# Second attention: the output projection in split products, one raw buffer for its weights, the keys' scale on ScalarE

## The chip, the cores and the metric

One Trainium2 chip, eight of its NeuronCores, one batch element of 128 tokens on each; the cores don't talk to each other. Each core runs one program with five instruction streams: TensorE (PE in the profile, its weight loads PEld), VectorE (DVE), ScalarE (ACT), GpSimd (POOL) and the queue of SyncE (SP), which issues the large DMAs. The streams are written out by hand and meet only at semaphores. The metric is the device time of the slowest core in microseconds (us).

## The reference, cut to what matters

```python
x = x + attn(cond(x, L0_cond_weight, adapter), wq, wk, wv, wo)       # first attention, 32 heads of 16
q, k, v = x @ Wq.T, x @ Wk.T, x @ Wv.T                               # 32 query heads, 8 key heads, 128 wide
q, k = rope(rmsnorm(q) * q_norm_w), rope(rmsnorm(k) * k_norm_w)      # rmsnorm: one scale for a row and head
k_all, v_all = concat(k_cache[pages], k), concat(v_cache[pages], v)  # 512 cached keys and 128 new ones
p = softmax(mask(q @ k_all.T * SCALE))
o = concat(p @ v_all for 32 heads) @ Wo.T                            # Wo: 512 x 4096
x = x + o @ kernel + bias + lora(o)
```

All in float32. The output projection of a key head's group (4 query heads, 512 columns of Wo) is a product of 128 x 512 by 512 x 512; the eight groups' products are added up.

## The kernel before, in words

The first attention and the preparation take about the first 60 us. The second attention then runs in eight groups, one for each key head with its four query heads (GROUPS = 8, R2 = 4). A group i does scores (`scores2`), softmax (`max2`, `exp2`, `inverse2`, `norm2`), transposes of the probabilities (`p2T`, five chunks of 128 keys), products with the values (`pv`) and the output projection (`wo2`); during group i the projections of group i + 1 are made too (`proj`, rotary embedding `rope_q` and `rope_k`, `newton` for the inverse root of the mean square).

Float32 products are mostly made as three fp32r products: each operand x is split into a high part (a copy rounded to fp32r) and a low part (x minus the high part), and high by high, high by low and low by high are summed. The high part is made by ScalarE or VectorE, the low part by VectorE or GpSimd. The output projection `wo2_heads` (L1423 to L1431) does not do this: four float32 matmuls of 512 columns for a group, from `OT` (a copy that ScalarE makes in `o2_out`) and the raw weights `wo2_w`, of which there are two buffers. TensorE does it for group i - 1 within group i: after `cached_kT(i + 1)` and ahead of the transposes `q2T(i + 1)`. SyncE loads the weights of group i + 1 when `wo2(i - 1)` is through.

Order of the streams in a middle group, 1 to 6 (names as in the code):

- TensorE: scores2 0 to 3 (with the last pv of the group before), proj (512 columns for the queries, 256 for key and value), p2T 0 and 1, cached_kT, wo2(i - 1), q2T(i + 1), p2T 2, pv 0, p2T 3, pv 1, p2T 4, new_kT(i + 1), pv 2, pv 3. `p2T` of a head waits for its `norm2`.
- VectorE: max2 0 and 1, norm2 0, max2 2 and 3, norm2 1 to 3, rope_q(i + 1), rope_k, low parts of the probabilities 0 and 1 and of the cached keys, two high parts of a weight, accumulate(i - 1), `scale_k(i + 1)` (L623 to L631: the key times its inverse root), low parts.
- ScalarE: exp2 0 and 1, o2_out(i - 1), exp2 2 and 3, squares for the norms, high parts of probabilities, keys, weights, queries, and v_high(i + 1) at the end.
- GpSimd: two `split_weight` lows of group i + 1 (with two of them at the end of the iteration before: four in a row), split_v(i), rope_q(i + 1), rope_k(i + 1), newton(i + 1). After newton the next four lows start.
- SyncE: load_weight(i + 3) when GpSimd has made the lows of group i + 1, then the output weight of group i + 1.

In the last group TensorE makes `wo2(6)` in two halves around scores2(7, 3); group 7's own projection is made transposed from the raw weights (`wo2T_last`). Places 3 and 4 of the last group's probabilities have buffers of their own (`own_h`, `own_l`).

Of the kernel before, what the change touches and what calls it, by code (L numbers as in the profile page):

```python
# [14 lines left out]
P = 128  # L15
# [55 lines left out]
def build_program(nc, I, out):  # L71
    ctx = ExitStack()
    with ctx:
# [32 lines left out]
        wo2_w = [sb(f"wo2_w{k}", [P, R2, D]) for k in range(2)]  # L106
# [57 lines left out]
        own_h, own_l = s2("own_h", [P, KC - 3, D], R32), s2("own_l", [P, KC - 3, D], R32)  # L164
        OT = s2("OT", [P, R2 * P])
# [72 lines left out]
        def pT2_parts(i, c):  # L238

            if own_place(i, c):  # L240
                return own_h[:, c - PT_PLACES, :], own_l[:, c - PT_PLACES, :]
            return PT_h[(KC * i + c) % 3][:, :], PT_l[(KC * i + c) % 3][:, :]
# [13 lines left out]
        def output_weight_loaded(e, g):  # L256
            e.wait_ge(ev(f"ld_wo2_{g % 2}"), 16 * (g // 2 + 1))
# [8 lines left out]
        def sync_program(e):  # L266
# [10 lines left out]
            def load_output_weight(g):  # L277

                since(e, "pe_wo2", g - 1)
                e.dma_start(wo2_w[g % 2][:, :, :], I["w_o2"][g, :, :, :]).then_inc(ev(f"ld_wo2_{g % 2}"), 16)  # L280
# [17 lines left out]
            load_output_weight(0)  # L298
# [16 lines left out]
        def pool_program(e):  # L315
# [79 lines left out]

            def split_v(i):
# [18 lines left out]
            for i in range(GROUPS):  # L415
# [3 lines left out]
                if 0 < i < GROUPS - 1:  # L419
                    split_v(i)  # L420
                if i == 0:
# [18 lines left out]
        def vector_program(e):  # L440
# [182 lines left out]
            def scale_k(i):  # L623
                e.wait_ge(ev("po_rstd"), norm_count(i, KEY if i == 0 else ALL))
                if i == 0:
                    e.wait_ge(ev("dv_rotated"), 1)
                else:
                    e.wait_ge(ev("po_rope_k"), i)
# [19 lines left out]
            def cached_kT_low(i):  # L648
# [3 lines left out]
                    .then_inc(ev("dv_kt"), 1)  # L652

# [59 lines left out]
            def probabilities(i):  # L713
# [9 lines left out]
                max2(i, 3)  # L723
                inverse2(i, 2)
# [6 lines left out]
                norm2(i, 3)  # L731

            def first_group():
# [11 lines left out]
                scale_k(1)  # L745
# [5 lines left out]
            def middle_group(i):  # L751
# [11 lines left out]
                scale_k(i + 1)  # L763
# [56 lines left out]
            scale_k(0)  # L820
# [17 lines left out]
        def scalar_program(e):  # L838
# [91 lines left out]
            def rstd_guess(i, cols=ALL):  # L930
                e.wait_ge(ev("ac_ln"), norm_count(i, cols))
                since(e, "po_rstd", norm_count(i - 1) if i else 0)
                since(e, "dv_k_scale", i)
# [34 lines left out]

            def exp2(i, h):
# [6 lines left out]
            def pT2_high(i, c):  # L976
                n = KC * i + c
                e.wait_ge(ev("pe_pt"), n + 1)
                if not own_place(i, c):
# [3 lines left out]
            def o2_out(i):  # L983
                e.wait_ge(ev("pe_pv"), KC * (i + 1))
                since(e, "pe_wo2", i)
                e.activation(OT[:, :], b5, ACT.Copy).then_inc(ev("ac_o"), 1)
# [689 lines left out]
```

## Time and profile before

| | |
|---|---|
| median of 3 runs | 209.73 us (209.43 to 210.44) |
| profiled execution, its own time | 211.67 us |
| its span, slowest core (core 2) | 209.9 us (the eight: 206.6 to 209.9) |
| PE busy | 195.1 us, 93% |
| PEld | 153.8 us, 73% |
| DVE | 147.8 us, 70% |
| ACT | 119.2 us, 57% |
| POOL | 102.9 us, 49% |
| DMA | 33.19 MB, mean 158 GB/s |

The span is from the first to the last instruction of the core; the execution's own time lies 1.8 us above it. A busy share is a mean over stages with different limits: what bounds a stage is read from the order of time and from the chain of waits. A row of the order of time gives start, duration, engine, line, operation, output and inputs, count, and in brackets how long the engine sat idle before it and what ended that.

### The profile page before, as it was taken

How to read it: one execution, taken by the hardware profiler on the slowest of the kernel's cores; microseconds unless marked ns; L12 is line 12 of the kernel's file. 1: busy time of each engine (PE TensorE's matmuls, PEld its weight loads, DVE VectorE, ACT ScalarE, POOL GpSimd, SP SyncE). 2: the span in 40 equal slices, each digit the busy share in tenths (PEclk: the TensorE clock that was granted, in tenths of full speed). 3: DMA queues.
4: the chain of work that ended last, by engine and by line, in shares of the span. 5: the costliest groups of instructions: out<-in, count | busy, mean ns of one | idle time of the engine just before them, and what ended most of it. 6: DMA issues, size and time to landing. Idle time of an engine off the chain costs nothing.

```text
span 209.9 us, 3544 instructions; the slowest of 8 cores (206.6 to 209.9 us)
## 1 busy us (share of the span) xinstructions
PE 195.1 (93%) x1105; PEld 153.8 (73%) x1105; DVE 147.8 (70%) x390; ACT 119.2 (57%) x354; POOL 102.9 (49%) x125
## 2 busy tenths in 40 slices
PE   7679999849969799999999999999999999999994
PEld 6468454648749568679968968986996887786993
DVE  1722598304798779978799889877879998677541
ACT  2221899211528577945865785785577578664500
POOL 4602500324430878399089459818927963670000
PEclk9999999975999999999999999999999999999999
DMA  5989999928699970741814435172300500510001
GB/s 81 206 206 309 322 347 312 337 102 263 155 290 307 315 292 10 299 147 56 293 20 191 148 152 200 21 285 72 128 0 3 200 0 0 156 50 0 0 3 50
DMA packets 6388, 33.19 MB, mean 158 GB/s; under 512 B 1345, under 2 KB 1857, under 8 KB 3810
## 3 DMA queue, kind: packets, MB, share of 16 engines
q1 hardware_dynamic: 4898, 27.72, 40.1%
q0 software_dynamic: 1472, 5.24, 9.0%
q8 instruction: 9, 0.15, 0.3%
q14 instruction: 9, 0.07, 0.1%
HBM read 32.70 MB, written 0.26 MB: 157 GB/s over the span
## 4 chain that ended last, share of the span: by engine, by line
PE 68%; DMA 18%; DVE 5%; POOL 3%; ACT 3%; issue 2%; SPq 1%; DVEq 0%; ACTq 0%; POOLq 0%
PE bank L1412 12%; DMA k_raw<-in_k_rows,rows 10%; PE pair L1428 10%; PE bank L1375 6%; DMA wa<-in_w_qkv 4%; PE pair L1360 4%; PE pair L1356 4%; PE pair L1357 4%; PE pair L1375 3%; PE bank L1284 2%; PE bank L1263 2%; PE bank L1285 2%; PE bank L1288 2%; PE pair L1321 2%; DMA lw<-in_adapters,rows 2%
## 5 line engine op out<-in xcount | busy, mean ns | idle before, releaser
L361 POOL TENSOR_TENSOR wg_l<-w_raw,wg_h 128x768 fp32r<-128x768 f32 x26 | 47.7, 1864 | 15.1 <-ACT wg_h L967 13.3
L973 ACT ACTIVATE prob<-prob,stats 128x640 f32<-128x640 f32 x32 | 26.6, 832 | 14.6 <-DVE stats L661 14.6
L661 DVE CUSTOM_DVE_ANT_0 prob<-pair,key_mask,stats 128x640 f32<-128x640 f32 x32 | 28.0, 876 | 6.0 <-PE pair L1360 6.0
L388 POOL TENSOR_TENSOR qk<-qk,qk_sin 128x512 f32<-128x512 f32 x7 | 8.9, 1278 | 28.3 <-DVE qk_sin L589 28.2
L1428 PE MATMUL pair<-wo_w,OT 128*128 128x512 f32 x48 | 21.6, 592 | 0.0
L1356 PE MATMUL pair<-KT_h,QT_h 128*128 128x320 f32 x64 | 20.6, 321 | 0.5 <-DVE QT_l L640 0.5
L1360 PE MATMUL pair<-KT_h,QT_l 128*128 128x320 f32 x64 | 19.9, 310 | 0.2 <-DVE QT_l L635 0.2
L1357 PE MATMUL pair<-KT_l,QT_h 128*128 128x320 f32 x64 | 19.8, 309 | 0.0
L673 DVE TENSOR_SCALAR prob<-prob,stats 128x640 f32<-128x640 f32 (+2 forms) x33 | 18.3, 579 | 0.3
L981 ACT ACTIVATE PT_h<-bank 128x512 fp32r<-128x512 f32 x26 | 15.4, 598 | 5.4 <-PE bank L1375 5.4
L680 DVE TENSOR_TENSOR PT_l<-bank,PT_h 128x512 fp32r<-128x512 f32 x26 | 17.2, 681 | 1.8 <-ACT PT_h L981 1.8
L398 POOL TENSOR_TENSOR V_l<-v_raw,V_h 128x512 fp32r<-128x512 f32 x8 | 11.7, 1459 | 12.2 <-ACT V_h L961 12.2
L1375 PE MATMUL bank<-consts,prob 128*128 128x128 f32 x104 | 15.4, 273 | 0.1
L1428 PEld LDWEIGHTS pair<-wo_w,OT 128*128 128x128 f32 x48 | 8.7, 190 | 8.6 <-issue 8.6
L1356 PEld LDWEIGHTS pair<-KT_h,QT_h 128*128 128x128 f32 x64 | 12.1, 188 | 2.3 <-DVE QT_l L640 1.0
L1375 PEld LDWEIGHTS bank<-consts,prob 128*128 128x128 f32 x104 | 12.4, 140 | 1.6 <-issue 0.3
L868 ACT ACTIVATE p<-p,nm 128x128 f32<-128x128 f32 x32 | 12.3, 386 | 0.9 <-DVE nm L514 0.9
L1412 PE MATMUL bank<-PT_h,V_h 128*128 128x512 f32 x28 | 12.9, 459 | 0.0
L1357 PEld LDWEIGHTS pair<-KT_l,QT_h 128*128 128x128 f32 x64 | 12.0, 188 | 0.8 <-issue 0.2
L1284 PE MATMUL bank<-wg_h,xT_h 128*128 128x512 f32 x28 | 11.2, 402 | 1.4 <-DVE wg_l L573 1.4
L1360 PEld LDWEIGHTS pair<-KT_h,QT_l 128*128 128x128 f32 x64 | 12.0, 188 | 0.4 <-DVE QT_l L635 0.4
L1412 PE MATMUL bank<-PT_l,V_h 128*128 128x512 f32 x28 | 11.2, 400 | 0.0
(229 smaller groups left out, 508.3 us busy)
## 6 DMA issues: line engine op xcount, KB each, us to landing
w_raw<-in_w_qkv SPq DMA_DIRECT2D x8, 1536.0 KB, 7.9
wo_w<-in_w_o SPq DMA_DIRECT2D x8, 1024.0 KB, 5.3
wa<-in_w_qkv SPq DMA_DIRECT2D x4, 384.0 KB, 6.7
la<-in_lora_a SPq DMA_DIRECT2D x1, 1024.0 KB, 11.5
wo<-in_w_o SPq DMA_DIRECT2D x1, 1024.0 KB, 20.1
kern<-in_lora_b SPq DMA_DIRECT2D x1, 1024.0 KB, 30.3
kern<-in_ffn_kernel SPq DMA_DIRECT2D x1, 1024.0 KB
xT<-in_x_t SPq DMA_DIRECT2D x1, 256.0 KB, 4.4
```

Of the source, the lines that this page charges most:

```text
L361: e.tensor_tensor(lo, raw, f32(hi), ALU.subtract).then_inc(ev("lo_w"), 1)
L661: e.tensor_tensor_reduce(out=prob[:, h, :].rearrange("p (a k) -> p a k", a=2), in0=pair[h % 2][:, :, 0:KEYS // 2], in1=key_mask[:, :].rear ...
L673: e.tensor_scalar(out=prob[:, h, keys], in0=prob[:, h, keys], scalar1=inv2[:, h:h + 1], scalar2=None, op0=ALU.mult).then_inc(ev("dv_norm"), 1)
L680: e.tensor_tensor(lo, pT2_bank(i, c), f32(hi), ALU.subtract)\
L973: e.activation(prob[:, h, :], prob[:, h, :], ACT.Exp, bias=nm2[:, h:h + 1], scale=-1.0, accum_out=sum2[:, h:h + 1]).then_inc(ev("ac_exp2"), 1)
L981: e.activation(pT2_parts(i, c)[0], pT2_bank(i, c), ACT.Copy).then_inc(ev("ac_pt"), 1)
L1356: e.matmul(o, QT_h[:, hc], KT_h[:, ks2], start=True, stop=False)
L1357: e.matmul(o, QT_h[:, hc], KT_l[:, ks2], start=False, stop=False)
L1360: last = e.matmul(o, QT_l[:, hc], KT_h[:, ks2], start=False, stop=True)
L1375: last = e.transpose(t[:, P * h:P * (h + 1)], prob[:, h, P * c:P * (c + 1)], ident)
L1412: last = e.matmul(b5, v, p, start=(c == 0 and m == 0), stop=(c == KC - 1 and m == 2))
L1428: last = e.matmul(wo2_bank(i), OT[:, P * h:P * (h + 1)], wo2_w[i % 2][:, h, :], start=(h == 0), stop=(h == R2 - 1))
```

## The change

The output projections of groups 0 to 6 become three fp32r products: high by high, low by high, high by low, twelve matmuls for a group (`wo2_high`, `wo2_low`). For them the weights are split, head by head (128 x 512 each): ScalarE makes four high parts for a group, GpSimd three low parts (heads 0 to 2), VectorE the fourth. The attention output is split too: `o2_high` on ScalarE (in `o2_out`'s place), `o2_low` on VectorE. There is one raw buffer instead of two, loaded in four pieces for a group, each when the low part of the same head of the group before is made. The split parts have one buffer each, so a group's highs and lows wait for `wo2` of the group before; the last group's two own places lie in these buffers. The key's scale for groups 1 to 7 moves from VectorE to ScalarE. Group 7's own projection is as before.

```diff
 POOL, iteration i
                 if 0 < i < GROUPS - 1:
                     split_v(i)
+                    for h in POOL_HEADS:
+                        split_output_weight(i - 1, h)
...
                 elif i + 2 == GROUPS:
                     for c in range(C // 2):
                         kernel_low(c)
+                    for h in POOL_HEADS:
+                        split_output_weight(i, h)
                     split_v(i + 1)
...
+            def split_output_weight(g, h):
+                raw, hi, lo = output_weight_piece(g, h)
+                output_weight_high(e, g, h)
+                since(e, "pe_wo2", g)
+                e.tensor_tensor(lo, raw, f32(hi), ALU.subtract).then_inc(ev("po_wo2l"), 1)
 DVE, probabilities(i)
                 max2(i, 3)
+                if i > 0:
+                    o2_low(i - 1)
                 inverse2(i, 2)
                 norm2(i, 1)
...
                 norm2(i, 3)
+                if i > 0:
+                    split_output_weight(i - 1, R2 - 1)
 DVE, last_group
+                split_output_weight(i - 1, R2 - 1)
                 max2(i, 0)
+                o2_low(i - 1)
                 max2(i, 1)
 DVE, middle_group
                 accumulate(i - 1)
-                scale_k(i + 1)
 ACT, end of first_group
                 split_weight(2, 3)
+                for h in range(R2):
+                    split_output_weight(0, h)
 ACT, middle_group, after the high parts of the weights
+                split_output_weight(i, 0)
+                scale_k(i + 1)
                 q2T_high(i + 1)
                 pT2_high(i, 2)
                 pT2_high(i, 3)
+                split_output_weight(i, 1)
                 pT2_high(i, 4)
                 new_kT_high(i + 1)
...
+                v_high(i + 1)
+                split_output_weight(i, 2)
+                split_output_weight(i, 3)
 PE
-                for h in heads:
-                    last = e.matmul(wo2_bank(i), OT[:, P * h:P * (h + 1)], wo2_w[i % 2][:, h, :],
-                                    start=(h == 0), stop=(h == R2 - 1))
+            wo2_high: for h in heads: e.matmul(wo2_bank(i), OT_h[h], wo2_h[:, h, :], ...)
+            wo2_low:  for h in range(R2): e.matmul(o, OT_l[h], wo2_h[:, h, :], ...)
+                      for h in range(R2): e.matmul(o, OT_h[h], wo2_l[:, h, :], ...)
 SP, iteration i
-                if i + 1 < GROUPS:
-                    load_output_weight(i + 1)
+                if i > 0:
+                    for h in (0, 1, 2, 3):
+                        load_output_weight(i, h)
```

`proj(i + 1)` for key and value, which writes the bank that `o2_low` reads, now waits for `o2_low` as well as for `o2_high`.

## Rows read from the trace of the kernel before

**Rows 1.** Busy time by engine in two periods of a group (scores to scores).
```profile
112.78:130.62 17.84, 17.84 (x102) 14.59 (x101) 15.54 (x35) 12.06 (x33) 12.27 (x14) 1.00 0.40 150
...
166.28:184.12 17.84, 17.84 (x102) 14.59 (x101) 14.07 (x33) 12.67 (x35) 10.37 (x13) 1.00 0.18 58
```
**Rows 2.** Order of time of PE in group 3.
```profile
117.00 0.40 PE L1284 MATMUL bank<-wg_h,xT_h 128*128 128x512 f32 x1
...
119.77 0.28 PE L1106 MATMUL bank<-wg_h,xT_h 128*128 128x256 f32 x1
...
121.21 1.03 PE L1375 MATMUL bank<-consts,prob 128*128 128x128 f32 x8
...
122.52 3.60 PE L1428 MATMUL pair<-wo_w,OT 128*128 128x512 f32 x8
125.95 0.60 PE L1301 MATMUL pair<-consts,qk 128*128 128x128 f32 x4
```
**Rows 3.** Order of time of POOL around group 3.
```profile
108.81 7.31 POOL L361 TENSOR_TENSOR wg_l<-w_raw,wg_h 128x768 fp32r<-128x768 f32 x4
116.08 1.56 POOL L398 TENSOR_TENSOR V_l<-v_raw,V_h 128x512 fp32r<-128x512 f32 x1
122.63 1.28 POOL L388 TENSOR_TENSOR qk<-qk,qk_sin 128x512 f32<-128x512 f32 x1 [4.99 <-DVE qk_sin L589]
...
124.95 0.51 POOL L377 TENSOR_TENSOR stats<-stats 128x5 f32<-128x5 f32 x1
125.55 0.42 POOL L378 TENSOR_SCALAR stats<-stats 128x5 f32<-128x5 f32 x1
126.05 0.20 POOL L379 TENSOR_TENSOR stats<-stats 128x5 f32<-128x5 f32 x1
...
126.64 7.31 POOL L361 TENSOR_TENSOR wg_l<-w_raw,wg_h 128x768 fp32r<-128x768 f32 x4
```
**Rows 4.** Groups of POOL by line, operation and shape.
```profile
L365 POOL TENSOR_TENSOR wg_l<-kern,wg_h 128x512 fp32r<-128x512 f32 x4 | 5.1, 1297 | 0.1
```
**Rows 5.** Order of time of DVE in group 3.
```profile
115.94 0.55 DVE L673 TENSOR_SCALAR prob<-prob,stats 128x640 f32<-128x640 f32 x1
...
118.37 0.53 DVE L673 TENSOR_SCALAR prob<-prob,stats 128x640 f32<-128x640 f32 x1
...
119.23 1.00 DVE L673 TENSOR_SCALAR prob<-prob,stats 128x640 f32<-128x640 f32 x2
121.27 0.69 DVE L587 TENSOR_TENSOR qk<-bank,tabs 128x512 f32<-128x512 f32 x1 [1.04 <-issue]
...
124.86 1.02 DVE L568 CAST wg_h<-w_raw 128x768 fp32r<-128x768 f32 x2
...
126.76 1.87 DVE L630 TENSOR_TENSOR qk<-qk,stats 128x128 f32<-128x128 f32 x1
```
**Rows 6.** Order of time of DVE, then of POOL, in group 1.
```profile
80.59 1.43 DVE L673 TENSOR_SCALAR prob<-prob,stats 128x640 f32<-128x640 f32 x1
...
84.76 1.00 DVE L673 TENSOR_SCALAR prob<-prob,stats 128x640 f32<-128x640 f32 x2
...
76.21 5.46 POOL L361 TENSOR_TENSOR wg_l<-w_raw,wg_h 128x768 fp32r<-128x768 f32 x3 [1.30 <-DVE wg_h L568]
82.32 1.29 POOL L398 TENSOR_TENSOR V_l<-v_raw,V_h 128x512 fp32r<-128x512 f32 x1 [0.65 <-ACT V_h L961]
```
**Rows 7.** DVE's two lows of a weight, shortest, median and longest in ns.
```profile
L573 DVE TENSOR_TENSOR wg_l<-w_raw,wg_h x2: 946/1762/2579, 48.5 to 57.9; 128x768 fp32r<-128x768 f32 x2
```
**Rows 8.** Order of time of ACT: first exponential of group 1, high parts in group 6.
```profile
79.43 0.84 ACT L973 ACTIVATE prob<-prob,stats 128x640 f32<-128x640 f32 x1 [1.02 <-DVE stats L661]
...
177.05 2.21 ACT L992 ACTIVATE wg_h<-kern 128x512 fp32r<-128x512 f32 x4
```
**Rows 9.** Order of time of DVE: first maximum of the last group.
```profile
185.19 0.88 DVE L661 CUSTOM_DVE_ANT_0 prob<-pair,key_mask,stats 128x640 f32<-128x640 f32 x1 [0.71 <-PE pair L1360]
```
**Rows 10.** DMA issues by tile: count, size, median us to landing.
```profile
wo_w<-in_w_o SPq DMA_DIRECT2D x8, 1024.0 KB, 5.3
```

More of the change, by code:

```diff
@@ L105, in build_program @@
         w_raw = [sb(f"w_raw{k}", [P, C, WC]) for k in range(2)]
-        wo2_w = [sb(f"wo2_w{k}", [P, R2, D]) for k in range(2)]
+        wo2_w = sb("wo2_w", [P, R2, D])
         wg_h = [sb(f"wg_h{k}", [P, C, WC], R32) for k in range(2)]
@@ L254, in weight_piece, with output_weight_piece, output_weight_loaded, output_weight_high @@
             return w_raw[g % 2][:, c, :], wg_h[g % 2][:, c, :], wg_l[g % 2][:, c, :]
-        def output_weight_loaded(e, g):
-            e.wait_ge(ev(f"ld_wo2_{g % 2}"), 16 * (g // 2 + 1))
+        def output_weight_piece(g, h):
+            return wo2_w[:, h, :], wo2_h[:, h, :], wo2_l[:, h, :]
+        POOL_HEADS = range(R2 - 1)
+        def output_weight_loaded(e, g, h):
+            e.wait_ge(ev(f"ld_wo2_{h}"), 16 * (g + 1))
+        def output_weight_high(e, g, h):
+            e.wait_ge(ev("ac_wo2h"), R2 * g + h + 1)
+        def output_weight_low(e, g, h):
+            if h in POOL_HEADS:
+                e.wait_ge(ev("po_wo2l"), len(POOL_HEADS) * g + h + 1)
+            else:
+                e.wait_ge(ev("dv_wo2l"), g + 1)
         def weight_loaded(e, g):
@@ L967, in split_weight, with scale_k, split_output_weight @@
                 e.activation(hi, raw, ACT.Copy).then_inc(ev("ac_wh"), 1)
+            def scale_k(i):
+                e.wait_ge(ev("po_rstd"), norm_count(i))
+                e.wait_ge(ev("po_rope_k"), i)
+                k = qk[:, R2, :, :].rearrange("p a d -> p (a d)")
+                e.activation(k, k, ACT.Copy, scale=rstd[:, R2:R2 + 1]).then_inc(ev("ac_k_scale"), 1)
+            def split_output_weight(g, h):
+                raw, hi, lo = output_weight_piece(g, h)
+                output_weight_loaded(e, g, h)
+                since(e, "pe_wo2", g)
+                e.activation(hi, raw, ACT.Copy).then_inc(ev("ac_wo2h"), 1)
             def exp2(i, h):
@@ L1026, in first_group @@
                 split_weight(2, 3)
+                for h in range(R2):
+                    split_output_weight(0, h)
             def middle_group(i):
@@ L1293, in proj @@
                     since(e, "ac_o", i - 1)
+                    since(e, "dv_o", i - 1)
                     split_mm(b5[:, 0:2 * HD2], [(xT_h[:, c, :], xT_l[:, c, :], wg_h[w][:, c, QC:], wg_l[w][:, c, QC:])
@@ L1421, in wo2_bank_free, with wo2_high, wo2_low @@
                     since(e, "dv_acc", i)
-            def wo2_heads(i, heads):
+            def wo2_high(i, heads):
                 e.wait_ge(ev("ac_o"), i + 1)
-                output_weight_loaded(e, i)
                 for h in heads:
-                    last = e.matmul(wo2_bank(i), OT[:, P * h:P * (h + 1)], wo2_w[i % 2][:, h, :],
-                                    start=(h == 0), stop=(h == R2 - 1))
-                if R2 - 1 in heads:
-                    last.then_inc(ev("pe_wo2"), 1)
+                    output_weight_high(e, i, h)
+                    e.matmul(wo2_bank(i), OT_h[:, P * h:P * (h + 1)], wo2_h[:, h, :], start=(h == 0), stop=False)
+            def wo2_low(i):
+                o = wo2_bank(i)
+                e.wait_ge(ev("dv_o"), i + 1)
+                for h in range(R2):
+                    e.matmul(o, OT_l[:, P * h:P * (h + 1)], wo2_h[:, h, :], start=False, stop=False)
+                for h in range(R2):
+                    output_weight_low(e, i, h)
+                    last = e.matmul(o, OT_h[:, P * h:P * (h + 1)], wo2_l[:, h, :], start=False, stop=(h == R2 - 1))
+                last.then_inc(ev("pe_wo2"), 1)
             def wo2(i):
                 wo2_bank_free(i)
-                wo2_heads(i, range(R2))
+                wo2_high(i, range(R2))
+                wo2_low(i)
             def acc_T():
@@ L1448, in wo2T_last @@
                 i = GROUPS - 1
-                output_weight_loaded(e, i)
+                for h in range(R2):
+                    output_weight_loaded(e, i, h)
                 e.wait_ge(ev("ac_accT"), 1)
```

69 lines of the change are left out of this document (40 added, 29 removed).

## The prediction

> **What bounds the kernel now.** I read the busy time by engine first, stage by stage. In groups 2 to 5 of the second attention (four periods of 17.83 to 17.84 us, the first and the last of them in [rows 1]) TensorE is busy for the whole period at the full clock (1.00), so nothing makes it wait there; VectorE, ScalarE and GpSimd have 2 to 7 us to spare. In the order of time of TensorE [rows 2] the projection that changes takes 125.95 - 122.52 = 3.43 us of each period. So a shorter projection is worth its whole saving, as long as no other engine's loop through the group becomes longer than TensorE's. The next views are therefore the loops of GpSimd and VectorE [rows 3, 5], and how the two stand to each other [rows 6, 7].
>
> GpSimd's loop: four lows of a weight (7.31), the low of the values (1.56), idle 4.99 until VectorE has the rotary products, the rotary sums and the small steps of newton, then the next four lows; 126.64 - 108.81 = 17.83 from lows to lows [rows 3]. Without the idle time it is 17.83 - 4.99 = 12.84 us of work.
>
> **TensorE's part.** Twelve fp32r matmuls of 512 columns (the queries' projection) take 119.77 - 117.00 = 2.77 us [rows 2]. The new projection is twelve of the same shape: 3.43 - 2.77 = 0.66 us saved in a group, seven times 4.6 us at most. This is the whole gain; it can't be larger, since nothing else that TensorE does is shortened.
>
> **GpSimd's part.** Three lows of 128 x 512 are added between the low of the values and the rotary sum, just where the 4.99 us lie idle. The same operation at the same shape is kern's low: 1.30 us [rows 4]. 3 x 1.30 = 3.9, so GpSimd's loop becomes 12.84 + 3.9 = 16.7 us, under the 17.84 - 0.66 = 17.2 that TensorE would need. By this count alone the change fits, with 0.5 us to spare.
>
> **The two engines keep each other out.** The rows don't let that count stand. In group 1 a norm of VectorE (tensor_scalar, 128 x 640, SBUF to SBUF) began at 80.59 within GpSimd's third low (76.21 + 5.46 = 81.67), took 1.43 instead of 0.53 and ended 0.35 after that low [rows 6]. The key's scale at 126.76 took 1.87 beside a low that began at 126.64 [rows 5], and a low of VectorE with both inputs in SBUF 2.58 instead of 0.95 [rows 7]. It is mutual: the low of the values takes 1.29 alone [rows 6] and 1.56 where norm 0 (115.94) falls at its start [rows 3, 5]. So a norm, a cast or a subtraction of two SBUF tiles on VectorE and a subtraction on GpSimd run one after the other.
>
> Today norms 1 to 3 fall at 118.37 to 120.23 [rows 5], inside GpSimd's idle stretch of 117.64 to 122.63. The three new lows fill just that stretch. VectorE also gets a low of its own (head 3, two SBUF inputs) behind norm 3: by rows 7, 0.95 for 768 columns, so about 0.65 for 512. What can't overlap any more is 3 x 0.5 (norms) + 0.65 = 2.15 us, and GpSimd's loop becomes 16.7 + 2.15 = 18.8 us: already more than the 17.84 of today, whoever goes first.
>
> Who goes first decides what comes on top. Alternation: the second norm waits out a GpSimd low, the third norm another, and when the last low is through VectorE still has norm 3 or its own low and the two rotary products (2 x 0.65) to do while GpSimd waits for them: 18.8 + 1.3 = 20.1. Norms back to back: GpSimd's last low runs beside the rotary products, which read PSUM, and the loop is 18.8 to 19.0. The row nearest to this is newton's step at 124.95 against two casts in a row (124.86 to 125.88): it ended at 125.46, just behind the first cast (half of 1.02), and only the next step (125.55, 0.42 instead of about 0.2) waited for the second [rows 3, 5]. The waiting engine got its turn between two instructions of the other. That is alternation, though with a tiny operation; I take 19.8, near that end, and keep 18.8 and 20.3.
>
> The Trainium skill (SBUF — State Buffer, section "Who interferes with whom") says that the two share a pair of ports as an exclusive lock, held by whoever issues first for the whole instruction. By that rule a low issued while norm 2 runs goes ahead of norm 3, which gives the 20.1; the step at 124.95 agrees.
>
> TensorE feels it at once, since the transposes of the probabilities (121.21) wait for norm 3: it ends at 120.23 now [rows 2, 5], about 1.3 us before its last head is needed, and two lows and the added low part of the attention output push it back by some 3 us.
>
> **Other edits.** The low of the attention output on VectorE reads PSUM, so it isn't held up by GpSimd; 0.68 us like its neighbours, in front of norm 1, partly beside the wait for exp2. It is inside the above. The scale's move takes up to 1.87 us from VectorE and adds one 128 x 128 operation to ScalarE behind newton; nothing waited for VectorE there, so I count 0, and -0.2 to +0.5 in a group as bounds (what it delays is the queries' high part). ScalarE's four highs at 2.21 / 4 = 0.55 [rows 8] go into its idle time in the middle groups: 0; if that cover were gone, 2.2. The four pieces of the load: the whole 1 MB lands in 5.3 us [rows 10], so a piece lands in 1.3 (a quarter) to 5.3; it is issued at a low of GpSimd, about 5 us or more before ScalarE's first high of it could begin (that one waits for the projection anyhow): 0 at either end.
>
> Group 1: ScalarE has 1.02 us idle ahead of the first exponential at 79.43 and now does 2.2 us of highs there, 1.2 late; but norm 0 behind it is held up until 82.02 already, so only 0.2 of that shows. From there GpSimd's low of the values ends near 84.8, and norm 1, low, norm 2, low, norm 3 in turn end at 84.8 + 3 x 0.45 + 2 x 1.25 = 88.7 instead of 85.76 [rows 6]: +2.9, -0.66 for the projection, +0.7 because the rotary sum and the key's scale come later: +2.9.
>
> Last group: VectorE's low of head 3 stands ahead of the first maximum (185.19, [rows 9]) and waits for ScalarE's last high, which comes behind the values' high: the maximum is 1.5 to 2 us late, of which the scores and the projection that TensorE does meanwhile hide one. Between -0.6 (all hidden, projection shorter) and +1.5; I take +0.9.
>
> **Sum.** Group 1 +2.9; groups 2 to 6: 5 x (19.8 - 17.84) = +9.8; last group +0.9: together +13.6 us. The profiled execution has a span of 209.9 and a time of 211.67; against that time it is 225.3, against the median of the runs shown (1.94 below it) 209.73 + 13.6 = 223.3. I say 223.3.
>
> **Rivals.**
> 1. The norms go back to back: 19.0 in groups 2 to 6 (+5.8), group 1 +1.5, last group +0.7: +8.0, 217.7. For it: VectorE's next instruction starts before the one ahead has ended (two norms in 1.00 instead of 1.1). Against it: the step at 124.95.
> 2. The lock matters little and TensorE stays the bound: the lows slip between the norms or the phase of GpSimd settles where norms meet newton's small steps. Then groups 2 to 6 give 5 x 0.66 = 3.3, group 1 about 0 (0.66 against the late exponentials), last group +0.3: 206.7, faster. It decides if GpSimd's loop with its turns stays under 17.2. For it: the bare count of 16.7. Against it: rows 3 and 5 to 7.
> 3. Gain and turns cancel: a loop of 17.7 to 18.0, 209 to 210.5. That needs three of the four collisions to fall away.
> 4. ScalarE waits for a late piece and blocks the key's scale and the queries' high part: with a piece at 5.3 us behind the 1.5 MB load, up to 1 us in groups 1 to 4 on TensorE's path: 209.7 + 4 - 2 = 212. Against it: the room above.
>
> **How the numbers follow.** Forecast 0.52 (its own range 219.5 to 227.5), rival 1 0.23, rival 2 0.12, rival 3 0.06, rival 4 0.07. About 0.5% is what a measurement can tell from no change here. Faster: rival 2, 0.12. Same: rival 3, 0.06. Slower: the rest, 0.82. The range that leaves rivals 2 and 3 and the tail above 20.3 us a group out is 211.5 to 228.
>
> **What would show it.** Twelve matmuls for the projection in about 2.8 us on TensorE: the gain is there. GpSimd without the idle stretch ahead of the rotary sum, or with a short one. Norms 1 to 3 at 0.5 to 1.8 us, some of them ending just behind a GpSimd low; TensorE idle ahead of the transposes of the probabilities, released by the norms, 1 to 3 us a group; a period of 19 to 20 us in groups 2 to 5. Wrong if the norms stay at 0.5 beside the lows, if TensorE stays busy for the whole period, or if the wait in front of TensorE names ScalarE's high parts or a DMA.

## The result, and the profile after

The changed kernel takes 220.19 us (median of 4 runs, 219.43 to 220.65), the kernel before in the same comparison 209.67 (209.43 to 210.44): 1.049 times as long, 95% interval 1.045 to 1.053. It is slower by 10.5 us. The profiled execution of after took 219.43 us with a span of 217.6 on its slowest core (core 3); the granted clock is 0.992 in the mean on every core.

First the page of after: busy time, chain by line, and the costliest groups that are new or grew (columns as in [rows 4]).

```profile
PE 194.3 (89%) x1133; PEld 156.8 (72%) x1133; DVE 164.5 (76%) x397; ACT 135.6 (62%) x389; POOL 133.3 (61%) x146
...
DMA k_raw<-in_k_rows,rows 9%; PE bank L1479 9%; DVE prob L711 9%; DVE prob L699 5%; ACT prob L1029 5%; PE bank L1442 4%; DMA wa<-in_w_qkv 4%; PE pair L1423 3%; ACT sq_junk L941 3%; PE pair L1442 2%; PE pair L1495 2%; PE pair L1502 2%; PE pair L1505 2%; DMA lw<-in_adapters,rows 2%; PE pair L1427 2%
...
L711 DVE TENSOR_SCALAR prob<-prob,stats 128x640 f32<-128x640 f32 (+2 forms) x33 | 34.3, 1063 | 0.3
...
L420 POOL TENSOR_TENSOR wo_l<-wo_w,wo_h 128x512 fp32r<-128x512 f32 x21 | 29.8, 1446 | 0.0
...
L1442 PE MATMUL bank<-consts,prob 128*128 128x128 f32 x104 | 17.1, 277 | 4.7 <-DVE prob L711 4.6
```

The norms (L711) now take 1063 ns in the mean and 34.3 us in all; uncontended they take about 530 ns for 640 columns [rows 5]. They stand in the chain with 9% of the span, and the transposes of the probabilities (L1442) wait for them. That is most of the story of the middle groups; the order of time shows how it comes about. Group 4 of after on core 3, GpSimd, then VectorE, then TensorE (rows that overlap a cut are taken from narrow windows, so each norm and low stands by itself):

```profile
137.36 1.30 POOL L420 TENSOR_TENSOR wo_l<-wo_w,wo_h 128x512 fp32r<-128x512 f32 x1
138.62 1.57 POOL L420 TENSOR_TENSOR wo_l<-wo_w,wo_h 128x512 fp32r<-128x512 f32 x1
140.15 1.51 POOL L420 TENSOR_TENSOR wo_l<-wo_w,wo_h 128x512 fp32r<-128x512 f32 x1
143.89 1.30 POOL L408 TENSOR_TENSOR qk<-qk,qk_sin 128x512 f32<-128x512 f32 x1 [2.23 <-DVE qk_sin L619]
...
134.66 1.59 DVE L711 TENSOR_SCALAR prob<-prob,stats 128x640 f32<-128x640 f32 x1
...
138.51 0.53 DVE L711 TENSOR_SCALAR prob<-prob,stats 128x640 f32<-128x640 f32 x1
139.04 1.51 DVE L711 TENSOR_SCALAR prob<-prob,stats 128x640 f32<-128x640 f32 x1
140.47 1.55 DVE L711 TENSOR_SCALAR prob<-prob,stats 128x640 f32<-128x640 f32 x1
141.94 0.68 DVE L685 TENSOR_TENSOR wo_l<-wo_w,wo_h 128x512 fp32r<-128x512 f32 x1
142.54 0.68 DVE L617 TENSOR_TENSOR qk<-bank,tabs 128x512 f32<-128x512 f32 x1
143.14 0.68 DVE L619 TENSOR_TENSOR qk_sin<-bank,tabs 128x512 f32<-128x512 f32 x1
...
140.17 0.76 PE L1442 MATMUL pair<-consts,prob 128*128 128x128 f32 x3
142.07 0.33 PE L1442 MATMUL pair<-consts,prob 128*128 128x128 f32 x1 [1.14 <-DVE prob L711]
143.03 1.17 PE L1495 MATMUL pair<-wo_h,OT_h 128*128 128x512 f32 x4
144.04 1.08 PE L1502 MATMUL pair<-wo_h,OT_l 128*128 128x512 f32 x4
144.96 1.07 PE L1505 MATMUL pair<-wo_l,OT_h 128*128 128x512 f32 x4
145.87 0.60 PE L1365 MATMUL pair<-consts,qk 128*128 128x128 f32 x4
```

Read it from the lows. Norm 1 (138.51) gets through in 0.53, and the second low behind it takes 1.57 instead of 1.30. Norm 2 (139.04) ends at 140.55, 0.36 after that low's end at 140.19; norm 3 ends at 142.02, 0.36 after the third low's end at 141.66. The two engines take turns, one instruction each. Norm 0 (134.66, 1.59) was held up in the same way by the last low of a weight ahead of these rows. TensorE has done the transposes of three heads by 140.9 and sits idle 1.14 us until norm 3 is through. Then VectorE makes its own low and the two rotary products, for which GpSimd waits 2.23 us (4.99 before, [rows 3]). The projection runs from 143.03 to 145.87, 2.84 us: the gain is there, and it is smaller than what stands in front of it.

The time by stage, from the first scores of a group to the first scores of the next, on cores that had the full clock in that stage (us). Kernels 1 to 10 are the experiments below; they ran on other chips, where the granted clock fell in some stretches for the kernel before too, so they are compared by these stages and not by their totals, and the times given for 5, 6 and 9 are medians of the runs that the lower clock did not make longer. In all, 1 to 4 took 212.5, 217.6, 219.2 and 222.8 us in the median where the kernel before took 220.2, and 7, 8 and 10 took 219.75, 220.93 and 221.95 in one run each; the times that had been expected of 1, 2 and 4 were missed, that of 3 by 0.3 us, and no conclusion below rests on them.

| kernel | group 1 | groups 2 to 5, each | group 6 | scores of group 7 to the end |
|---|---|---|---|---|
| before | 18.07 | 17.83 | 17.83 | 25.7 |
| after | 20.77 | 19.28 | 19.08 | 27.25 (cores 1 and 3: 28.4 and 28.5) |
| 1 no lows on GpSimd | 17.97 | 17.57 | 17.46 | 26.2 |
| 2 norms in the other form | 19.99 | 18.12 | 17.65 | 27.1 |
| 3 scale back on VectorE | 20.05 | 19.08 | 19.08 | 26.6 (cores 4 to 7: 26.2) |
| 4 last group's order | 20.77 | 19.28 | 19.07 | 27.3 |
| 5 three edits together | 19.26 | 17.31 and 17.70 in turn | 17.3 | 25.6 |
| 6 before, scale on ScalarE | 17.83 | 17.83 | 17.83 | 25.7 |
| 7 last group quiet | 20.76 | 19.28 | 19.08 | 25.6 to 25.9 (cores 2 and 3: 27.3 and 27.1) |
| 8 small pieces | 20.76 | 19.28 | 19.08 | 27.2 |
| 9 four edits together | 18.41 | 17.34 and 17.68 in turn on cores 2, 4 and 6; up to 17.99 on the others, once 18.44 | 17.34 to 17.72 | 25.6 |
| 10 highs later, alone | 20.02 | 19.28 | 19.08 | 27.3 |

After against before: 2.70 in group 1, 4 x 1.45 = 5.8 in groups 2 to 5, 1.25 in group 6, 1.55 in the last stretch: 11.3 us, and 1.2 more on cores 1 and 3. The spans differ by only 217.6 - 209.9 = 7.7, because the profiled execution of before was late ahead of group 1: its first scores of group 1 start at 73.7 to 76.9 us on the eight cores against 71.3 to 73.1 after, and on the slowest core TensorE waited 2.7 us for the gathered keys against 0.8 after. No edit of the change takes effect that early: the first load that differs is issued at 50.7 us or later, and group 0 takes 20.6 us on seven of the eight cores in both.

### The profile page after: what moved, and what is told of

Its sections match the earlier page's. It is cut to its first block, busy times and chain, and to the rows that moved or that the text cites. A ratio compares the mean times of both kernels' runs of the same rounds, so it can differ in the third digit from the quotient of the medians.

```text
span 217.6 us, 3744 instructions; the slowest of 8 cores (215.5 to 217.6 us)
## 1 busy us (share of the span) xinstructions
PE 194.3 (89%) x1133; PEld 156.8 (72%) x1133; DVE 164.5 (76%) x397; ACT 135.6 (62%) x389; POOL 133.3 (61%) x146
## 4 chain that ended last, share of the span: by engine, by line
PE 43%; DVE 18%; DMA 16%; ACT 10%; POOL 5%; issue 5%; SPq 1%; DVEq 0%; ACTq 0%; POOLq 0%
DMA k_raw<-in_k_rows,rows 9%; PE bank L1479 9%; DVE prob L711 9%; DVE prob L699 5%; ACT prob L1029 5%; PE bank L1442 4%; DMA wa<-in_w_qkv 4%; PE pair L1423 3%; ACT sq_junk L941 3%; PE pair L1442 2%; PE pair L1495 2%; PE pair L1502 2%; PE pair L1505 2%; DMA lw<-in_adapters,rows 2%; PE pair L1427 2%
## 5 line engine op out<-in xcount | busy, mean ns | idle before, releaser
L1029 ACT ACTIVATE prob<-prob,stats 128x640 f32<-128x640 f32 x32 | 26.6, 831 | 15.2 <-DVE stats L699 14.8
L711 DVE TENSOR_SCALAR prob<-prob,stats 128x640 f32<-128x640 f32 (+2 forms) x33 | 34.3, 1063 | 0.3
L420 POOL TENSOR_TENSOR wo_l<-wo_w,wo_h 128x512 fp32r<-128x512 f32 x21 | 29.8, 1446 | 0.0
L1442 PE MATMUL bank<-consts,prob 128*128 128x128 f32 x104 | 17.1, 277 | 4.7 <-DVE prob L711 4.6
L1424 PE MATMUL pair<-KT_l,QT_h 128*128 128x320 f32 x64 | 20.1, 314 | 0.0
L424 POOL TENSOR_TENSOR V_l<-v_raw,V_h 128x512 fp32r<-128x512 f32 x8 | 12.1, 1508 | 10.5 <-ACT V_h L1005 10.5
L1023 ACT ACTIVATE wo_h<-wo_w 128x512 fp32r<-128x512 f32 x28 | 16.6, 626 | 2.8 <-PE pair L1505 2.8
L1442 PEld LDWEIGHTS bank<-consts,prob 128*128 128x128 f32 x104 | 12.6, 140 | 7.8 <-DVE prob L711 6.5
L1442 PE MATMUL pair<-consts,prob 128*128 128x128 f32 x56 | 9.6, 277 | 2.4 <-DVE prob L711 2.3
## 6 DMA issues: line engine op xcount, KB each, us to landing
wo<-in_w_o SPq DMA_DIRECT2D x1, 1024.0 KB, 20.1
```

What stands on the lines that cost most here:

```text
L420: e.tensor_tensor(lo, raw, f32(hi), ALU.subtract).then_inc(ev("po_wo2l"), 1)
L711: e.tensor_scalar(out=prob[:, h, keys], in0=prob[:, h, keys], scalar1=inv2[:, h:h + 1], scalar2=None, op0=ALU.mult).then_inc(ev("dv_norm"), 1)
L1023: e.activation(hi, raw, ACT.Copy).then_inc(ev("ac_wo2h"), 1)
L1029: e.activation(prob[:, h, :], prob[:, h, :], ACT.Exp, bias=nm2[:, h:h + 1], scale=-1.0, accum_out=sum2[:, h:h + 1]).then_inc(ev("ac_exp2"), 1)
L1424: e.matmul(o, QT_h[:, hc], KT_l[:, ks2], start=False, stop=False)
L1442: last = e.transpose(t[:, P * h:P * (h + 1)], prob[:, h, P * c:P * (c + 1)], ident)
```

## The experiments

The theory is that of the prediction: lows on GpSimd and norms on VectorE take turns, and VectorE, with TensorE behind it, becomes late. Against it stand: GpSimd's loop is too long by itself; ScalarE waits for a late piece of weights; the moved scale is the cost; the last group's order is.

### 1. GpSimd's three lows left out

The edit in short; the lows go in groups 1 to 6, and the next pieces are then loaded when the high parts are made.

```diff
 POOL
-                    for h in POOL_HEADS:
-                        split_output_weight(i - 1, h)
 PE, third product
-    OT_h[h] x wo2_l[:, h, :]
+    OT_h[h] x (wo2_h if h in POOL_HEADS else wo2_l)[:, h, :]
```

> The changed kernel without GpSimd's three lows of the output weight; TensorE's third product of heads 0 to 2 reads the high part in their place, so it does the same twelve matmuls, and the next pieces are loaded when the high parts are made. Part of the computation is left out. Theory A (GpSimd's added lows and VectorE's norms keep each other out): GpSimd idles again ahead of the rotary sum, norms 1 to 3 go back to about 0.53 us, the period of groups 2 to 5 falls from 19.28 to 17.2 to 17.6 us, and the time to 207 to 211 us. Theory B (ScalarE's four highs, the scale's move and the loads in pieces set the period): the period stays above 18.8 and the time above 217 us.

Groups 2 to 5 take 17.57 us. GpSimd and VectorE in group 4, core 2, order of time:

```profile
130.57 1.54 POOL L424 TENSOR_TENSOR V_l<-v_raw,V_h 128x512 fp32r<-128x512 f32 x1
136.62 1.30 POOL L408 TENSOR_TENSOR qk<-qk,qk_sin 128x512 f32<-128x512 f32 x1 [4.50 <-DVE qk_sin L615]
...
133.22 0.53 DVE L707 TENSOR_SCALAR prob<-prob,stats 128x640 f32<-128x640 f32 x1
...
133.75 0.99 DVE L707 TENSOR_SCALAR prob<-prob,stats 128x640 f32<-128x640 f32 x2
```

Norms 1 to 3 are back at 0.5 us, GpSimd's idle stretch at 4.50, and TensorE has no wait left in the group. Theory A holds: the three lows cost 19.28 - 17.57 = 1.71 us a group (the earlier loads of this edit are no part of that, as experiment 8 shows). It also shows what the new projection is worth where those lows don't get in the way: 17.83 - 17.57 = 0.26 us a group, not 0.66. The projection itself is 0.6 shorter here too (2.86). Most of the rest comes back in the scores of the first two heads and the product behind them, which take 2.70 us from the first start to the scores of the third head instead of 2.46; TensorE never sits idle there, its matmuls only start up to 0.15 us further apart. Why they do no run took apart.

### 2. The norms in the form that also writes a sum

```diff
 DVE, norm2
-  tensor_scalar(prob, prob, scalar1=inv2, scalar2=None, op0=mult)
+  tensor_scalar(prob, prob, scalar1=inv2, scalar2=0.0, op0=mult, op1=add, accum_out=norm_sum)
```

 Theory A: the norms take about 0.75 us whether a GpSimd low runs or not, GpSimd's three lows 3.8 us together instead of 4.30, the period of groups 2 to 5 falls to 17.3 to 18.2 us and the time to 209 to 214 us, although VectorE has 0.9 us more to do in a group. Theory B: nothing gained, 220 us or more. Should this form keep GpSimd out too, the norms reach 1.5 to 1.8 us and the time is 220 to 226.

The same arithmetic, the same lows beside it. Group 4, core 2, VectorE and GpSimd in order of time:

```profile
136.24 0.86 DVE L713 TENSOR_SCALAR_CACHE_REDUCE prob<-prob,stats 128x640 f32<-128x640 f32 x1
...
137.03 0.87 DVE L713 TENSOR_SCALAR_CACHE_REDUCE prob<-prob,stats 128x640 f32<-128x640 f32 x1
...
137.83 1.20 DVE L686 TENSOR_TENSOR wo_l<-wo_w,wo_h 128x512 fp32r<-128x512 f32 x1
...
134.65 3.83 POOL L421 TENSOR_TENSOR wo_l<-wo_w,wo_h 128x512 fp32r<-128x512 f32 x3
140.30 1.30 POOL L409 TENSOR_TENSOR qk<-qk,qk_sin 128x512 f32<-128x512 f32 x1 [1.83 <-DVE qk_sin L620]
```

A norm takes 0.87 wherever it falls (0.75 was expected), more than the 0.53 it takes alone in the old form and much less than the 1.5 beside a low; three lows take 3.83, as long as they would alone. The period falls to 18.12, within the 17.3 to 18.2 expected: 1.16 us less, though each norm is longer than one that runs alone. So turns between norms and lows are the larger part of what the lows cost; the 1.16 is not simply a share of the 1.71, since the edit also frees norm 0, which a low holds up in experiment 1 too (1.59). VectorE's own low of head 3, with two SBUF inputs, is still held up (1.20 instead of 0.68). The form isn't free: between the first scores of group 0 and of group 1, where none of the new lows run, the stage takes 21.55 instead of 20.60.

The Trainium skill (SBUF — State Buffer, section "Who interferes with whom") says that `tensor_scalar` can contend with GpSimd, "not the form that also writes out its accumulator", and that an operation with two SBUF inputs contends with GpSimd's reads. The rows agree with both.

### 3. The keys' scale back on VectorE

```diff
 DVE, middle_group
                 accumulate(i - 1)
+                scale_k(i + 1)
 ACT, middle_group
-                scale_k(i + 1)
                 q2T_high(i + 1)
```

> The changed kernel with the keys' scale back on VectorE, between the sum of the projections and the low part of chunk 2, as before the change. Theory A: VectorE idles 1.21 us at that place, and the scale, held up by a GpSimd low that starts just before it, costs up to 1.9 us there; the period stays at 19.28 or rises by up to 0.6: 219.5 to 224 us. Theory B with the scale's move as the cause: the period falls by 0.4 us or more and the time to 217 us or less.

19.08 in groups 2 to 5 (0.20 less), 20.05 in group 1 (0.72 less), 26.6 in the last stretch (0.65 less; 1.05 on cores 4 to 7): neither theory, the place of the scale does matter, a little in each stage. On VectorE it takes 0.28 us (core 0, group 4) and not the 1.9 expected, as no low runs beside it there. What the scale does in the changed kernel is seen on ScalarE of after (group 4, core 2):

```profile
147.54 0.40 ACT L1017 ACTIVATE qk<-qk,stats 128x128 f32<-128x128 f32 x1 [0.78 <-POOL stats L399]
147.84 0.58 ACT L990 ACTIVATE QT_h<-pair 128x512 fp32r<-128x512 f32 x1
148.32 0.59 ACT L1039 ACTIVATE PT_h<-bank 128x512 fp32r<-128x512 f32 x1
```

The queries' transposes were through by 146.5; their high part has to wait behind the scale, and the scale for newton on GpSimd, which the turns have made late.

In the last stretch the scale works through a turn. VectorE's low of head 3, which stands ahead of the first maximum, takes 1.78 us in after, where a GpSimd low begins 0.05 us ahead of it (rows at the last group, below). With the scale on VectorE it begins 0.71 us into such a low and takes 1.13 on cores 0 to 3; on cores 4 to 7 it begins 1.2 us into it and takes 0.69. The differences, 0.65 and 1.09, are the 0.65 and 1.05 of the stretch. (In experiment 2 the low takes 0.80 too and TensorE's wait behind it falls from 1.98 to 1.02, but the norms of the last group are longer there, and the stretch stays at 27.1.) On core 0:

```profile
190.38 1.13 DVE L692 TENSOR_TENSOR wo_l<-wo_w,wo_h 128x512 fp32r<-128x512 f32 x1 [1.60 <-ACT wo_h L1032]
```

### 4. The last group: VectorE's low of head 3 behind the third maximum

```diff
 DVE, last_group
-                split_output_weight(i - 1, R2 - 1)
                 max2(i, 0)
-                o2_low(i - 1)
                 max2(i, 1)
+                o2_low(i - 1)
                 inverse2(i, 0)
                 max2(i, 2)
+                split_output_weight(i - 1, R2 - 1)
```

> The changed kernel with VectorE's order in the last group changed: maxima of heads 0 and 1 first, then the low part of the attention output, and the low part of head 3 of the output weight behind the maximum of head 2. Theory A for the last group (the low part of head 3 stands ahead of the first maximum, waits for ScalarE's last high part and then for a GpSimd low, 1.78 us): TensorE's wait of 1.98 us ahead of the scores of head 2 goes, the stretch from the last group's first scores to the end falls from 28.5 us on the slowest core (27.2 on most) to 25.7 to 26.6, the time to 218 to 219 us. Otherwise 220.

27.3 on the core that lost least of its clock (core 2; 27.1 to 29.5 on the others), as in after: the order alone buys nothing, and the 25.7 to 26.6 expected of it were wrong. TensorE's wait of 2.0 us ahead of the scores is gone, but a wait of 1.5 us ahead of the transposes took its place (for the fourth maximum, which stands behind both on VectorE), because the low and the first norm now run against GpSimd's last two lows of the output kernel (core 3, order of time):

```profile
196.05 1.36 DVE L685 TENSOR_TENSOR wo_l<-wo_w,wo_h 128x512 fp32r<-128x512 f32 x1
197.33 1.57 DVE L711 TENSOR_SCALAR prob<-prob,stats 128x640 f32<-128x640 f32 x1
...
195.55 3.01 POOL L385 TENSOR_TENSOR wg_l<-kern,wg_h 128x512 fp32r<-128x512 f32 x2
...
199.82 0.33 PE L1442 MATMUL pair<-consts,prob 128*128 128x128 f32 x1 [1.54 <-DVE stats L699]
```

### 5. Three edits together

Experiments 2 (for groups 1 to 5 only), 3 and 4, and in the last group:

```diff
 POOL, after split_v(GROUPS - 1)
+                    e.wait_ge(ev("dv_norm"), R2 * GROUPS + 1)     # all norms done
                     for c in range(C // 2, C):
                         kernel_low(c)
```

> The changed kernel with three edits: norms of groups 1 to 5 in the form with a sum beside the product (0.96 us each in the second experiment, none of them held up by GpSimd's lows), the keys' scale back on VectorE, and in the last group VectorE's low of head 3 behind the third maximum with GpSimd's last two lows of the output kernel held back until the norms are through. Theory A (the turns between norms and lows, the scale in front of ScalarE's highs, and the same collision in the last group are the whole loss): group 1 18.5 to 19.5 us, groups 2 to 5 17.5 to 17.8, last stretch 25.6 to 26.4, in all 206 to 208.5, under the 209.7 of the kernel before. Theory B (GpSimd's loop with its three lows is too long by itself): groups 2 to 5 at 18.1 or more, 209.5 or more in all.

17.31 and 17.70 in turn in groups 2 to 5, 25.6 in the last stretch, 19.26 in group 1: theory A by the stages, so GpSimd's loop with its three lows is not too long by itself. On its chip it took 210.88 us against 211.50 of the kernel before: ratio 0.995 (0.991 to 0.999), about half a per cent faster, less than the 0.6% to 1.8% expected, and no more than the 0.5% that the prediction allows for no change. In the profiled execution some cores lost time to the clock (mean granted clock 0.951 to 1.00); the kernel before lost some on this chip too (0.957 to 0.992), and no trace of it there tells where. Groups 3 to 6 on core 1 and groups 3 and 4 on core 2 (stretch, its length, busy time of PE, PEld, DVE, ACT, POOL, granted clock, DMA share, GB/s):

```profile
107.64:177.65 70.01, 69.74 (x417) 60.96 (x416) 65.89 (x155) 57.49 (x150) 63.80 (x66) 1.00 0.34 106
```
```profile
110.49:148.62 38.13, 38.13 (x210) 34.32 (x208) 33.01 (x79) 28.37 (x74) 31.59 (x33) 0.85 0.48 139
```

At 0.85 in the mean a group takes 19.07 us instead of 17.5. The 0.85 is no mixture of the two levels, 1.2 and 2.4 GHz: its reduced parts show 0.81 of the full clock, as in the last row of experiment 7. TensorE is busy in nearly the whole of both stretches, so it is the bound again.

### 6. The kernel before with the scale moved

```diff
 DVE                                     ACT, ahead of q2T_high(i + 1)
-                scale_k(i + 1)         +                scale_k(i + 1)
```

> The kernel before with one part of the change alone: the scale of the keys of groups 1 to 7 made on ScalarE ahead of the queries' high part. Theory A (the move costs something only where newton comes late, and before it didn't): groups 2 to 5 at 17.83 as before, time within 0.5%. Theory B (the move by itself puts newton in front of the queries' high part): groups 2 to 5 at 18.0 or more, 1.5 us or more slower.

17.83 in groups 2 to 5, and 17.83 instead of 18.07 in group 1 (cores 2 and 3, at the full clock): theory A. The time is 211.05 us (two runs) against 211.50. By itself the move costs nothing and gains 0.24 us in group 1; it costs only beside the new lows.

### 7. The last group quiet

Experiment 4 with the wait of the last diff, and nothing else.

> The changed kernel with VectorE's low of head 3 of the last group behind the third maximum, as in the fourth experiment, and in addition GpSimd's last two lows of the output kernel held back until the last norm. Theory A (the last stretch is longer because VectorE's low and first norm are held up by GpSimd's lows): low 0.7 to 1.4, first norm 0.75, last stretch 25.7 to 26.5. Theory B (it is something else, the order or a late high part): 27.2 or more, as in the fourth experiment.

25.6 to 25.9 us on six cores; the two others (27.1 and 27.3) lost more of the full clock in that stretch. VectorE on core 1, and a stretch of core 2 (columns as in experiment 5):

```profile
192.85 0.68 DVE L686 TENSOR_TENSOR wo_l<-wo_w,wo_h 128x512 fp32r<-128x512 f32 x1
193.45 0.54 DVE L712 TENSOR_SCALAR prob<-prob,stats 128x640 f32<-128x640 f32 x1
...
200.00:205.00 5.00, 5.00 (x39) 5.00 (x38) 2.33 (x4) 2.36 (x6) 1.06 (x1) 0.81 0.01 3
```

Theory A: low and norm are at their lengths without a neighbour, and the last stretch is back at that of the kernel before. The wait without the new order was not run.

### 8. Small pieces

```diff
 SP, load_output_weight
+                cols = slice(0, D if g == 0 else D // 8)
-                e.dma_start(wo2_w[:, h, :], I["w_o2"][g, :, h, :])
+                e.dma_start(wo2_w[:, h, cols], I["w_o2"][g, :, h, cols])
```

> The changed kernel where the four pieces of output weights of groups 1 to 6 load 64 of 512 columns each (the other columns stay those of group 0: part of the data is left out). Theory A (turns): ScalarE's wait ahead of a piece goes, the period of groups 2 to 5 stays at 19.28. Rival (ScalarE waits for a late piece and holds up what stands behind it): the period falls by 0.3 us or more.

The period stays at 19.28, so the rival is out for this kernel. DMA issues by tile and ScalarE's waits in groups 2 to 5 (core 0; waited for in all, times, longest, in us):

```profile
wo_w<-in_w_o SPq DMA_DIRECT2D x28, 32.0 KB, 1.8
```
```profile
ACT qk L1018 <- POOL stats L400: 3.1, 4, 0.8
ACT wo_h L1024 <- PE pair L1506: 2.2, 4, 0.6
```

A piece lands in 1.8 us instead of 4.9 on that core, and ScalarE's waits are what they were (2.3 us for TensorE's projection, 3.1 for newton). One part of theory A fell: the wait ahead of the first high of a group doesn't go, since it was never for the piece but for the projection that frees the buffer.

### 9. Four edits together

Experiment 5 and, in group 1:

```diff
 ACT, first_group
-                for h in range(R2):
-                    split_output_weight(0, h)
 ACT, middle_group(1)
                 v_high(1)
+                split_output_weight(0, 0)
                 exp2(1, 2)
+                split_output_weight(0, 1)
                 exp2(1, 3)
+                split_output_weight(0, 2)
+                split_output_weight(0, 3)
```

> The kernel of the fifth experiment with a fourth edit: ScalarE's four high parts of group 0's output weights no longer stand in a row ahead of group 1's first exponential, but behind the values' high part and between and behind the last two exponentials. Theory A (in group 1 the highs make the exponentials late, and with them the low of the attention output, for which TensorE waits 1.0 us): group 1 falls from 19.26 to 17.8 to 18.3 us, the time by 1 us to 0.988 of the kernel before. Theory B (group 1 is late for the turns and the rotary sum): group 1 stays at 19.0 or more.

Group 1 falls to 18.41, by 0.85 instead of the 1.0 to 1.5 expected; TensorE's 1.0 us for the low of the attention output is gone, and 0.6 us for the norms is what is left:

```profile
PE pair L1460 <- DVE prob L721: 0.6, 2, 0.5
```

207.80 us against 209.01 of the kernel before on the same chip, ratio 0.9952 (0.9926 to 0.9977), not the 0.988 expected: the best version of the study, about half a per cent faster than the kernel before, again no more than the prediction allows for no change, though the interval leaves 1 out. All eight cores kept the full clock nearly throughout, and the spans are 203.0 to 205.8.

The groups of this kernel are not alike on all cores, and here the pieces of the output weight do come late. On core 7, group 2 takes 18.44 us at the full clock: ScalarE waits 2.63 us for a piece, and TensorE then 0.59 us for a high part that stands behind it. In the changed kernel ScalarE waited for no piece in the middle groups. How much of the other cores' longer groups is due to this was not taken apart.

```profile
105.82 0.63 ACT L1039 ACTIVATE wo_h<-wo_w 128x512 fp32r<-128x512 f32 x1 [2.63 <-DMA wo_w<-in_w_o]
```

### 10. The highs later, alone

The edit of the last diff on the changed kernel, and nothing else.

> The changed kernel with the move of ScalarE's four highs of group 0 alone. Theory A: group 1 falls from 20.77 by the 1.0 us or so that it falls in the ninth, to 19.5 to 20.0; groups 2 to 5 stay at 19.28. Theory B (the turns decide in group 1 as they do later): group 1 stays within 0.4 us of 20.77, since GpSimd's lows then meet the same norms.

Group 1 falls from 20.77 to 20.02, just outside the 19.5 to 20.0 of theory A and well outside the 0.4 us of theory B; the other stages stay. So 0.75 us of group 1's loss is ScalarE's highs ahead of its first exponential. In after (core 2) the first exponential stands behind them:

```profile
73.53 2.19 ACT L1023 ACTIVATE wo_h<-wo_w 128x512 fp32r<-128x512 f32 x4
75.61 0.82 ACT L1029 ACTIVATE prob<-prob,stats 128x640 f32<-128x640 f32 x1
```

## Why the prediction was right, and where its sizes were off

Slower, by turns between GpSimd's lows and VectorE's norms, was forecast and is what the runs show: without the lows the loss is gone (1), with norms that don't take part in the turns most of it is (2). The 223.3 us are 3.1 too many, and the sum is closer than its terms: the middle groups were put too long and the last one too short, which is luck.

- **TensorE's gain.** Twelve matmuls in 2.84 us instead of 3.43, as worked out from 2.77. That all of the 0.66 would reach the period if nothing else grew was too much: 0.26 a group in experiment 1, about 0.3 in 5 and 9.
- **GpSimd's bare count.** 16.7 us under TensorE's need of 17.2: borne out by experiment 5, where the three lows are in and the period is 17.5.
- **The turns.** Alternation was right (the rows of group 4). Its term was mis-sized: 3 x 0.5 us on GpSimd's loop for three norms. Measured, the three lows run from 137.36 to 141.66, 4.30 us instead of 3.9: 0.40 for 1.5, since a norm lengthens the low behind it by 0.2 to 0.3 only and norm 3 has no low behind it. The idle time ahead of the rotary sum is 2.23 where the sum had 0.65 + 1.3 = 1.95. So the 20.1 become 20.1 - 1.10 + 0.28 = 19.28, the period that was measured. The value taken, 19.8, was 0.5 too long, 2.1 us over groups 2 to 5, and 0.7 in group 6, which has two lows of the output kernel in place of four lows of a weight and took 19.08.
- **The scale.** Counted at 0 in the middle groups with bounds of -0.2 to +0.5, it costs 0.20 in each of groups 2 to 5, and 0.65 or more in the last stretch, which had no term for it (3); there it moves VectorE's low of head 3 against GpSimd's. The +0.7 in group 1 was for the later rotary sum and scale together; experiment 3 gives back 0.72 for the scale alone. "Nothing waited for VectorE there" was true of the kernel before, as experiment 6 shows. In the changed one newton is late, and the scale passes its lateness on to the queries' high part.
- **ScalarE's highs.** Nothing in the middle groups, as counted. In group 1 they cost 0.75, where the text gave them 0.2: it looked at norm 0 alone, which is held up anyway, and left out the exponentials and the low of the attention output behind it, for which TensorE waits 0.6 us.
- **Group 1** came to +2.70 against +2.9: the 0.55 too few for the highs and the turns counted too dear cancel, by luck.
- **The pieces.** 4.5 to 5.6 us to land (medians of the eight cores), near the upper bound of 5.3; they cost nothing in this kernel (8), and something in the faster one of experiment 9.
- **The last group.** +0.9 was forecast, +1.55 measured, and +2.8 on cores 1 and 3. The step that failed is how late the first maximum comes: 1.5 to 2 us was the forecast, and it comes 2.6 later (3.67 us after the group's first scores instead of 1.07). The wait for ScalarE's high, 1.34, was seen; the turn behind it was not. VectorE's low takes 1.78 instead of about 0.65, as GpSimd's third low of the output weight began 0.05 ahead of it; that low ends at 192.30 and VectorE's at 192.85. VectorE, GpSimd, TensorE, and the stretch after on core 3 and on core 2:

```profile
191.07 1.78 DVE L685 TENSOR_TENSOR wo_l<-wo_w,wo_h 128x512 fp32r<-128x512 f32 x1 [1.34 <-ACT wo_h L1023]
192.77 0.87 DVE L699 CUSTOM_DVE_ANT_0 prob<-pair,key_mask,stats 128x640 f32<-128x640 f32 x1
...
191.01 1.28 POOL L420 TENSOR_TENSOR wo_l<-wo_w,wo_h 128x512 fp32r<-128x512 f32 x1
192.25 1.71 POOL L424 TENSOR_TENSOR V_l<-v_raw,V_h 128x512 fp32r<-128x512 f32 x1
...
193.70 0.41 PE L1423 MATMUL pair<-KT_h,QT_h 128*128 128x320 f32 x1 [1.98 <-DVE stats L699]
...
196.22 0.47 PE L1423 MATMUL pair<-KT_h,QT_h 128*128 128x320 f32 x1
196.49 0.47 PE L1424 MATMUL pair<-KT_l,QT_h 128*128 128x320 f32 x1
...
194.00:199.00 5.00, 5.00 (x21) 4.40 (x20) 3.82 (x12) 2.41 (x7) 2.46 (x2) 0.66 0.55 172
...
194.00:199.00 5.00, 5.00 (x31) 4.42 (x30) 4.96 (x15) 3.30 (x8) 2.46 (x2) 1.00 0.29 93
```

  TensorE waits 1.98 us for the first maximum on every core; on cores 1 and 3 the granted clock is 0.66 in the mean of the 5 us after that wait, with matmuls of 320 columns 0.27 us apart (196.22 to 196.49) instead of 0.15, the lower of its two levels (1.2 GHz); on the six others it stays at 1.00. That is the other 1.2 us. No term of the sum stood for that.

The sum of the terms was +13.6, the stages show +11.3 (+12.5 on cores 1 and 3), the medians +10.5. What lies between stages and medians (0.8 to 2.0) was not taken apart; the time ahead of group 1, which the change doesn't touch, differed by 2 to 4 us between the two profiled executions. Of the rivals, norms back to back is out by the rows of group 4, the late piece by experiment 8, and the cancelling of gain and turns by the period of 19.28 itself. The one on the faster side named the right point: with the turns taken away GpSimd's loop fits, and the kernel of experiment 9 is faster than the kernel before, by 0.5% and not by the 1.4% worked out for it, since TensorE's full saving never reached the period. The late piece, out for the changed kernel, is seen again on core 7 of that faster one.

## What to carry to other kernels

An idle stretch on GpSimd is not free if VectorE runs something there that takes turns with it, as these norms did: look what VectorE runs in that stretch, line by line, before filling it. A norm that shows 0.53 us alone and 1.5 beside a GpSimd low can be made in the form that writes a sum, slower alone (0.95) and untouched beside it; use it only where the lows run. An operation moved to another engine at no cost in today's order can cost in tomorrow's, if it waits for something that the same change makes late. And a wait that costs nothing while another bound is longer, as that for the pieces did, has to be looked at again once that bound is gone.

## What the runs showed of the hardware that was not expected

The turns look unequal, and it is one rule for both sides. A norm beside a low takes 1.0 us more (1.5 instead of 0.53) and ends 0.36 after the low; so the first 0.17 of its 0.53 run beside the low's end. A low with a norm at its start takes 0.2 to 0.3 us more: the second low of group 4 begins at 138.62, 0.11 after norm 1, and ends at 140.19, which is 1.15 after the norm's end at 139.04, so 0.15 of its 1.30 run beside the norm's end. Each waits for what is left of the other, but for these 0.15 to 0.17 us, and a low of 1.3 leaves more to wait for than a norm of 0.5. The Trainium skill (SBUF — State Buffer, section "Who interferes with whom") says that whoever comes second is blocked until the first is through; the rows of both agree but for that overlap.

Cores of one execution of the same program ran at different granted clocks: in experiment 5, cores 0 and 1 at 1.00 and cores 2 and 3 at 0.85 over groups 3 and 4, with TensorE busy for 37.8 to 38.0 of 38 us on cores 0, 2 and 3 alike. In the profiled execution of after all eight cores kept 1.00 from 93 to 170 us, with TensorE busy 72.2 to 72.3 of 77; in experiment 4, with the same middle groups, cores 4 to 7 showed 0.87 to 0.88 between 93 and 135. The reduced clock in these stretches is 0.81 wherever a window holds nothing else (200 to 205 us in experiment 7), neither 1.2 nor 2.4 GHz. What decides when it is granted the runs don't tell. It cost experiment 4's cores 4 to 7 little once it was on (19.46 instead of 19.28 in group 3, where the turns set the period), 1.1 us in group 2, in which it began, and experiment 5's two cores 1.5 us a group (19.07 instead of 17.5, where TensorE sets it).
